# Early-fusion kernel: four bias buffers, and the down-projection's high x high and high x low as one 384-column matmul

## What was changed

Two things. The biases get four buffers instead of two, and those of tile t are loaded at the head of the loads of tile t instead of behind the store, after the loads of tile t+1; loops that went by two tiles go by four. In the down-projection w2's high and low parts lie side by side, so that high x high and high x low are one matmul of 384 columns into two halves of a PSUM bank; low x high is still one of 192 columns into the first half. VectorE adds the bias to the first half, then the second half to that. At the program's start SyncE meets the other engines before it waits for the clearing of the slots instead of after.

```diff
-        w2h = sb("w2h", [128, 2, FJ, C], F32R, stack=m_stack)
-        w2l = sb("w2l", [128, 2, FJ, C], F32R, stack=m_stack)
+        w2 = sb("w2", [128, 2, FJ, 2, C], F32R, stack=m_stack)
+        w2h, w2l = w2[:, :, :, 0, :], w2[:, :, :, 1, :]
+        yhalf = sb("yhalf", [128, 2, C], stack=m_stack)
...
-        b1 = sb("b1", [128, 2, FJ], stack=m_stack)
-        b2 = sb("b2", [128, 2, C], stack=m_stack)
+        b1 = sb("b1", [128, 4, FJ], stack=m_stack)
+        b2 = sb("b2", [128, 4, C], stack=m_stack)
...
+        def fours(eng, lo, hi, body):
+
+            n = (hi - lo) // 4
+            with eng.Fori(0, n) as q:
+                for k in range(4):
+                    body(q * 4 + lo + k, (lo + k) % 4)
+            for s in range(lo + 4 * n, hi):
+                body(s, s % 4)
...
             def load(t, k):
-                if isinstance(t, int) and t == 0:
+                e, r = expert(t), row(t)
+                if not isinstance(t, int) or t >= 3:
+                    sp.wait_ge(*at(tag, "yb", t * SUBS - SUBS))
+                biases_dma(sp, tag, e, k, b1_d, b2_d)
+                first = isinstance(t, int) and t == 0
+                if first:
+                    weights_in(sp, tag, e, w1_d, w2_d, t)
                     sp.wait_ge(*at(tag, "sent", 16 * 2 * NT))
                 sp.wait_ge(*at(tag, "xt", t + 1))
-                sp.dma_start(xraw[:, k, :, :], XS[bass.ds(row(t), SLOTS), :].rearrange("(i p) c -> p i c", p=ST)
-                             ).then_inc(flag(tag, f"x{k}"), 16)
-                weights_in(sp, tag, expert(t), w1_d, w2_d, t)
...
+                sp.dma_start(xraw[:, k % 2, :, :], XS[bass.ds(r, SLOTS), :].rearrange("(i p) c -> p i c", p=ST)
+                             ).then_inc(flag(tag, f"x{k % 2}"), 16)
+                if not first:
+                    weights_in(sp, tag, e, w1_d, w2_d, t)
...
-            def all_three(t, k):
+            def both(t, k):
                 load(t, k)
-                store(t - 3, 1 - k)
-                biases(t - 1, 1 - k)
...
+                store(t - 3, k + 1)
...
                 for j in range(FJ):
-                    for p, (h, w) in enumerate(((hh, w2h), (hh, w2l), (hl, w2h))):
-                        ins = nc.tensor.matmul(PS[0:rows, 4 + (k + i) % 2, 0:C], h[:, k, j, part], w[:, kw, j, :],
-                                               start=(j == 0 and p == 0), stop=(j == FJ - 1 and p == 2))
+                    parts = [(hl, w2h[:, kw, j, :], C), (hh, w2[:, kw, j, :, :].rearrange("p a c -> p (a c)"), 2 * C)]
+                    for h, w, n in parts if j else parts[::-1]:
+                        ins = nc.tensor.matmul(PS[0:rows, 4 + (k + i) % 2, 0:n], h[:, k, j, part], w,
+                                               start=(j == 0 and n == 2 * C), stop=(j == FJ - 1 and n == 2 * C))
                 ins.then_inc(flag(tag, "y"), 1)
...
                     for i in range(SUBS):
                         dve.wait_ge(*at(tag, "y", t * SUBS + i + 1 + 2 * SUBS))
-                        nc.vector.tensor_tensor(ysb[:, kt, i, :], PS[:, 4 + (kt + i) % 2, 0:C], b2[:, kt, :], ALU.add
+                        r = (kt + i) % 2
+                        nc.vector.tensor_tensor(yhalf[:, r, :], PS[:, 4 + r, 0:C], b2[:, kb, :], ALU.add
+                                                ).then_inc(flag(tag, "ya"), 1)
+                        dve.wait_ge(*at(tag, "ya", t * SUBS + i + 1))
+                        nc.vector.tensor_tensor(ysb[:, kt, i, :], PS[:, 4 + r, C:2 * C], yhalf[:, r, :], ALU.add
                                                 ).then_inc(flag(tag, "yb"), 1)
...
+            meet(sp, "sp")
             sp.wait_ge(signal("cleared"), 16 * rows.shape[0])
-            meet(sp, "sp")
```

More of the change, by code:

```diff
@@ L333, in early_fusion @@
                  "raw2": 16 * NTILE, "w1h": NTILE, "w2h": NTILE, "yb": SUBS * NTILE, "xt": NTILE, "up": FJ * NTILE,
-                 "y": SUBS * NTILE, "xhi": NTILE, "xlo": NTILE, "h": FJ * NTILE, "lo": FJ * NTILE, "used": NT, "half": NT}
+                 "y": SUBS * NTILE, "xhi": NTILE, "xlo": NTILE, "ya": SUBS * NTILE, "h": FJ * NTILE, "lo": FJ * NTILE, "used": NT, "half": NT}
         for k in range(2):
             n = (NTILE + 1 - k) // 2
-            FIRST.update({f"b{k}": 48 * n, f"x{k}": 16 * n, f"yst{k}": 16 * n})
+            FIRST.update({f"x{k}": 16 * n, f"yst{k}": 16 * n})
+        FIRST.update({f"b{k}": 48 * ((NTILE + 3 - k) // 4) for k in range(4)})
         FIRST.update({f"yg{r}": 32 * (NT // RING) for r in range(RING)})
@@ L551, in gathered_vector @@
             dve.wait_ge(*at(tag, "used", RING + NT))
[L556 to L562, removed]
+        def fours(eng, lo, hi, body):
[5 more added lines that the diff above has]
+                body(s, s % 4)
         def steps(eng, n, body, unrolled=False):
-            body(-1, 1, True, False, False)
+            body(-1, 3, True, False, False)
             body(0, 0, True, True, False)
@@ L570, in steps @@
                 for s in range(1, n - 1):
-                    body(s, s % 2, True, True, True)
+                    body(s, s % 4, True, True, True)
             else:
-                pairs(eng, 1, n - 1, lambda s, k: body(s, k, True, True, True))
-            body(n - 1, (n - 1) % 2, False, True, True)
-            body(n, n % 2, False, False, True)
+                fours(eng, 1, n - 1, lambda s, k: body(s, k, True, True, True))
+            body(n - 1, (n - 1) % 4, False, True, True)
+            body(n, n % 4, False, False, True)
         def weights_in(sp, tag, e, w1_d, w2_d, t):
@@ L604, in load @@
             def load(t, k):
-                if isinstance(t, int) and t == 0:
+                e, r = expert(t), row(t)
[5 more added lines that the diff above has]
+                    weights_in(sp, tag, e, w1_d, w2_d, t)
                     sp.wait_ge(*at(tag, "sent", 16 * 2 * NT))
                 sp.wait_ge(*at(tag, "xt", t + 1))
-                sp.dma_start(xraw[:, k, :, :], XS[bass.ds(row(t), SLOTS), :].rearrange("(i p) c -> p i c", p=ST)
-                             ).then_inc(flag(tag, f"x{k}"), 16)
-                weights_in(sp, tag, expert(t), w1_d, w2_d, t)
-            def biases(t, k):
-                biases_dma(sp, tag, expert(t), k, b1_d, b2_d)
+                sp.dma_start(xraw[:, k % 2, :, :], XS[bass.ds(r, SLOTS), :].rearrange("(i p) c -> p i c", p=ST)
+                             ).then_inc(flag(tag, f"x{k % 2}"), 16)
+                if not first:
+                    weights_in(sp, tag, e, w1_d, w2_d, t)
             def store(t, k):
+                r = row(t)
                 sp.wait_ge(*at(tag, "yb", t * SUBS + 3 * SUBS))
-                sp.dma_start(XS[bass.ds(row(t), SLOTS), :].rearrange("(i p) c -> p i c", p=ST), ysb[:, k, :, :]
-                             ).then_inc(flag(tag, f"yst{k}"), 16)
-            def all_three(t, k):
+                sp.dma_start(XS[bass.ds(r, SLOTS), :].rearrange("(i p) c -> p i c", p=ST), ysb[:, k % 2, :, :]
+                             ).then_inc(flag(tag, f"yst{k % 2}"), 16)
+            def both(t, k):
                 load(t, k)
-                store(t - 3, 1 - k)
-                biases(t - 1, 1 - k)
[L625 to L630, removed]
+                store(t - 3, k + 1)
+            for t in range(3):
+                load(t, t)
+            fours(sp, 3, NTILE, both)
             for t in range(NTILE - 3, NTILE):
-                store(t, t % 2)
-                if t == NTILE - 3:
-                    biases(NTILE - 1, (NTILE - 1) % 2)
+                store(t, t)
         def split(pool, tag, to, n, raw, hi, lo):
@@ L653, in body @@
                 pool.wait_ge(*at(tag, "up", t * FJ + FJ))
-                split(pool, tag, "w1", t + 1, raw1[:, :, :], w1h[:, k, :, :], w1l[:, k, :, :])
+                split(pool, tag, "w1", t + 1, raw1[:, :, :], w1h[:, k % 2, :, :], w1l[:, k % 2, :, :])
                 pool.wait_ge(*at(tag, "raw2", t * 16 + 16))
                 pool.wait_ge(*at(tag, "y", t * SUBS + SUBS))
-                split(pool, tag, "w2", t + 1, raw2[:, :, :], w2h[:, k, :, :], w2l[:, k, :, :])
-            pairs(pool, 0, NTILE, body)
+                split(pool, tag, "w2", t + 1, raw2[:, :, :], w2h[:, k % 2, :, :], w2l[:, k % 2, :, :])
+            fours(pool, 0, NTILE, body)
         def turn_in(pe, tag, t, k, x, rows):
@@ L700, in body @@
             def body(s, k, lead, cur, lag):
+                k = k % 2
                 if lead:
@@ L735, in body @@
                 if lead:
-                    high_in(act, tag, s + 1, 1 - k, SLOTS)
+                    high_in(act, tag, s + 1, 1 - k % 2, SLOTS)
                 if cur:
-                    act.wait_ge(*at(tag, f"b{k}", (s - k) * 24 + 48))
+                    act.wait_ge(*at(tag, f"b{k}", (s - k) * 12 + 48))
                     settle(act)
-                    hidden(act, tag, s, k, k, SLOTS, func)
+                    hidden(act, tag, s, k % 2, k, SLOTS, func)
             steps(act, NTILE, body)
```

(14 more changed lines are left out.)

## The program it belongs to

```python
def _L0_ffn_ref(x, Wg, W1, b1, W2, b2):          # E = 8 experts, top 2
    probs = jax.nn.softmax(x @ Wg, axis=-1)
    topk_w, topk_idx = jax.lax.top_k(probs, K)
    h = jax.nn.gelu(jnp.einsum('bsh,ehf->bsef', x, W1) + b1, approximate=False)
    expert_out = jnp.einsum('bsef,efh->bseh', h, W2) + b2
    sel = jnp.take_along_axis(expert_out, topk_idx[..., None], axis=2)
    return jnp.einsum('bskh,bsk->bsh', sel, topk_w)

def _L1_ffn_ref(...):                            # the same with relu, and a shared expert:
    sh = jax.nn.relu(xf @ sW1.T + sb1) @ sW2.T + sb2
    out = moe + 0.1 * K * sh
```

## The kernel as it stood

| | |
|---|---|
| time, median of 3 | 6709.75 us (6704.57 to 6725.77) |
| profiled execution | 6687.6 us, span 6685.4 us |
| busy: PE / DVE / ACT / POOL | 3965.9 / 3329.2 / 2807.7 / 1860.2 us |
| mean granted TensorE clock | 0.663 of full speed |
| window 3000 to 3200 us (routed): PE / DVE / ACT / POOL busy of 200 us | 126.74 / 47.62 / 56.47 / 74.83; clock 0.80, DMA share 0.26 |
| window 6404 to 6418 us (shared): PE / DVE / ACT busy of 14 us | 14.00 / 9.50 / 9.42; clock 1.00 |
| token load of a tile (288 KB, 74 times), issue to landing | median 3.0 us |
| second bias add on VectorE, 128 x 192 | median 358 ns |

### Profiler output for the unedited kernel

The page is one execution under the profiler, slowest core; times in us unless marked ns, Lnnn a source line. Parts: engine busy times, 40 slices in busy tenths (PEclk is TensorE's granted clock), DMA queues, the critical chain, the costliest instruction groups (busy, mean ns, idle before and its releaser), DMA issues. The chain is left out here.

```text
span 6685.4 us, 86171 instructions
## 1 busy us (share of the span) xinstructions
PE 3965.9 (59%) x25700; PEld 3081.9 (46%) x25700; DVE 3329.2 (50%) x6842; ACT 2807.7 (42%) x4321; POOL 1860.2 (28%) x1414
## 2 busy tenths in 40 slices
PE   2676677667666404666621777777774316666692
PEld 2254455445445404666521444444443316666682
DVE  2799999999999502222213444444446112222251
ACT  1687778778776202222210333443333112222251
POOL 0033233223222074333354000000000463333363
PEclk8655555555555556777765777777777557777796
DMA  5200000000000012222211000000000122222211
GB/s 206 90 0 0 0 0 0 0 0 0 0 0 0 5 43 94 87 87 87 91 47 35 1 1 1 1 1 1 1 1 3 27 77 88 86 86 86 72 36 46
DMA packets 194596, 248.54 MB, mean 37 GB/s; under 512 B 79146, under 2 KB 155680, under 8 KB 194326
## 3 DMA queue, kind: packets, MB, share of 16 engines
q1 hardware_dynamic: 126838, 210.14, 9.5%
q0 software_dynamic: 67584, 36.09, 2.5%
HBM read 161.52 MB, written 83.39 MB: 37 GB/s over the span
## 5 line engine op out<-in xcount | busy, mean ns | idle before, releaser
L677 PE MATMUL PS<-tokens_pair,w1h 128*128 128x384 f32 (+1 forms) x1620 | 553.9, 400 | 648.4 <-ACT hraw L728 639.0
L1090 POOL TENSOR_SCALAR pb<-ez,pscale,sc 118x708 bf16<-118x708 f32 x576 | 536.2, 932 | 1254.1 <-DVE pscale L1045 720.6
L515 POOL DMA_INDIRECT slots<-context,slot x192 | 315.6, 1644 | 1918.8 <-issue 1918.8
L897 PE MATMUL PS<-qk,qfix 32*118 32x354 bf16 x1152 | 474.6, 518 | 511.6 <-DVE yi L1020 499.2
L753 DVE TENSOR_TENSOR hl<-hraw,hh 128x384 fp32r<-128x384 f32 (+1 forms) x540 | 303.5, 569 | 897.5 <-ACT hraw L728 896.8
L677 PEld LDWEIGHTS PS<-tokens_pair,w1h 128*128 128x128 f32 x1620 | 361.7, 228 | 673.0 <-ACT hraw L728 662.6
L727 ACT ACTIVATE hh<-PS,b 128x384 fp32r<-128x384 f32 (+1 forms) x540 | 321.7, 596 | 784.7 <-DMA b<-in_m_b 743.0
L962 ACT ACTIVATE nfl<-PS,sbias 118x708 int32<-118x708 f32 x576 | 490.4, 851 | 341.3 <-DVE sbias L1013 341.3
L968 ACT ACTIVATE ez<-yi,sc 118x708 int32<-118x708 int32 x576 | 556.1, 965 | 0.0
L1020 DVE SCALAR_TENSOR_TENSOR yi<-PS,sbias,nfl 118x708 int32<-118x708 f32 x576 | 543.3, 943 | 0.9
L1008 DVE TENSOR_REDUCE smax<-PS 118x1 f32<-118x708 f32 x576 | 510.6, 886 | 39.6 <-PE PS L897 39.6
(11 more groups left out here) (259 smaller groups left out, 8473.7 us busy)
## 6 DMA issues: line engine op xcount, KB each, us to landing
raw<-in_m_w SPq DMA_DIRECT2D x75, 768.0 KB, 5.0
raw<-in_m_w SPq DMA_DIRECT2D x75, 576.0 KB, 3.7
slots<-zeros SPq DMA_DIRECT2D x81, 480.0 KB, 11.8
xraw<-slots SPq DMA_DIRECT2D x74, 288.0 KB, 3.0
slots<-ysb SPq DMA_DIRECT2D x74, 288.0 KB, 3.3
b<-in_m_b SPq DMA_DIRECT2D x75, 88.5 KB
pat<-in_patches SPq DMA_DIRECT2D x8, 588.0 KB, 3.6
out<-resid SPq DMA_DIRECT2D x8, 531.0 KB
```

The source lines that it names most:

```text
L677: ins = nc.tensor.matmul(PS[:, (2 * k + j) % 4, 0:n], w, XP[:, k, x, 0:n], start=(i == 0), stop=(i == len(parts) - 1))
L897: ins = nc.tensor.matmul(PS[0:TT, 2 * k + hf, 0:HS], qfix[32 * gi:32 * gi + 32, g, :], qk[32 * gi:32 * gi + 32, 3 + g, hf * HS:(hf + 1) * HS],
L1090: nc.gpsimd.tensor_scalar(pb[:, u % 2, :], ez[:, u % HEADS, :].bitcast(F32), pscale[:, u % HEADS:u % HEADS + 1], sc[0:TT, 14:15], ALU.mult ...
```

## Expected

It took routed steps to be bound by a chain through the DMA queue, with ScalarE waiting for biases. At 13.0 us per step, 74 x 10.75 = 795 us less some for filling gave 5920 us, range 5840 to 6080.

## On the chip

Faster: a run takes 9.6% less time than it did.

The change takes the kernel from 6711.23 us (6704.57 to 6725.77) to 6074.49 us (6054.7 to 6085.4): ratio 0.9045, 95% interval 0.9014 to 0.9076. The profiled executions went from 6685.4 to 6052.9 us.

The account below looks back on a forecast made before the run.

Parts of the forecast that it names:

- the wait goes wholly: Routed steps: with four bias buffers ScalarE's whole wait for biases goes, 23.75 - 10.2 = 13.5 us.
- what bounds the step next: Routed steps, once the bias wait is gone: the token load, no step much under 12.6 us; 13.0 us taken.
- the token load: Routed steps: issued 9.5 us after the start of the step's last matmul, a median of 3.0 us to land.
- an engine that is mostly idle: VectorE, which gets the second add of 0.36 us, three per step; it was said to be mostly idle.
- the point: Whole kernel: the forecast time of 5920 us, from 13.0 us per routed step.
- dearer case: Routed steps: if TensorE's clock stays low behind short idles, steps of 14.7 us would give 6040 us.
- floor: Routed steps: the token load's issue and landing keep a step from being much under 12.6 us.
- the merged down-projection: TensorE: 0.9 us less per step, mostly hidden by the token chain in routed stages; 5 to 14 us in 16 shared steps.

## Review

### Why the time fell by 9.5%, and why the step stopped at 15.2 us and not 13.0

**Main cause.** The time fell because ScalarE no longer waits for bias loads. Before, the biases of a tile stood in the queue behind a weight load that waited for GpSimd's split, and in the middle of the first routed stage ScalarE waited 327.2 / 32 = 10.2 us a step for them; with four buffers they are loaded ahead of their own tile's tokens and weights, and the wait is gone. With that part alone (bias buffers and load order, the old down-projection) the kernel took 6052.28 us against 6701.03, ratio 0.9037 (0.9018 to 0.9055); the whole change has 0.9045 (0.9014 to 0.9076).

**Right: the wait goes wholly.** The prediction took the whole 10.2 us out of a 23.75 us step. No bias wait is left in the trace, and a middle step fell from 23.68 to 15.22 us.

**Wrong: what bounds the step next.** It named the token load (no step much under 12.6 us), put the step at 13.0 us and the time at 5920 us, and called VectorE an engine that is mostly idle. The step measured 15.22 us: 2.2 us more, and 2.2 x 74 = 163 us is about the 154 us by which 6074.49 us lies above the point. The token load was not what held the step (TensorE waited 0.4 us for tokens in 29 steps). VectorE did: its low-part subtraction of the hidden block went from 558 to 1374 ns, VectorE was busy 332.88 of 460 us (109.29 before), and TensorE waited 71.3 / 29 = 2.5 us a step for the output add that VectorE does after the subtractions. That the time still lies inside the range of 5840 to 6080 us is in part luck: two of its four runs, 6083.63 and 6085.4 us, lie above it.

**In part the clock.** The prediction's dearer case was a step of 14.7 us, if TensorE's clock stayed low behind short idles. That happened too, but the idle was the wait for VectorE. In one step the third sub-tile started behind a wait of 1.91 us, ran at a granted clock of 0.51 and took 2911.58 - 2908.27 = 3.3 us; its six blocks of 0.29 us at full clock would be 1.7. Of 28 steps, 13 at a mean granted clock of 0.83 to 0.85 took 15.5 to 15.9 us, and three at 0.98 or 0.99 took 14.3. By these, an estimated 15.2 - 14.3 = 0.9 us of the 2.2 us is the low clock and the rest the wait itself; no run separates the two. Over 2640 to 3000 us the granted clock rose from 0.78 to 0.91 with the change, and to 0.95 with the raw hidden block in PSUM (the kernel of the next paragraph), while TensorE was busy 223.11, 300.27 and 320.87 of the 360 us.

**Why the subtraction is longer.** It reads two operands from SBUF, and now runs while GpSimd splits the next weights. In the trace each stretched subtraction (1.56, 1.82, 3.85 us) ends 0.4 us after a GpSimd instruction ends, and the next one takes 0.55 us. Before, the bias wait kept the two apart: in the step of the earlier trace rows, ScalarE's first block behind the wait started at 3065.93 us, and GpSimd's last split had ended at 3059.64 + 3.42 = 3063.06:

```profile
3059.64 3.42 POOL L643 TENSOR_TENSOR w1l<-raw,w1h 128x1536 fp32r<-128x1536 f32 x1 [0.18 <-POOL w1h L640]
```

With the raw block kept in PSUM, so that the subtraction has only one SBUF operand, and all loads, splits and matmuls as they were (TensorE then waits for the subtraction before it reuses the bank), it took 558 ns beside the same splits, a step 13.21 us, and the kernel 5924.02 us, ratio 0.8841 (0.8816 to 0.8866). The mean step and the time are close to the prediction's 13.0 and 5920 us, and there the token load is indeed a wait (39.1 us in about 28 steps). Its floor did not hold, though: 13 of 27 steps took 11.0 to 12.0 us, and TensorE worked through one of 11.0 us without a pause; the other 14 took 13.3 to 17.2. So the agreement is one of means, and partly luck.

The Trainium skill, "SBUF — State Buffer", section "Who interferes with whom", states that a VectorE instruction with two SBUF inputs contends with a GpSimd instruction that reads SBUF, that one with at most one SBUF input (outside VectorE's two-port modes) does not, and that this contention is an exclusive lock. The traces agree on all three: 1374 ns on average with two SBUF operands, 558 ns with one, and one subtraction per GpSimd instruction while blocked. Read against the timeline before, this would have pointed at the collision, if not at its size: the splits of GpSimd lie in the first 9 us of a step (3054.05 to 3063.06 us), just where the hidden block would move.

**Right in kind, off in size: the merged down-projection.** The prediction gave it 0.9 us of TensorE time per step, mostly hidden in the routed stages, and 5 to 14 us in the shared stage. In the whole change it is worth nothing that these runs can tell (0.9037 without it, 0.9045 with it), and the shared stage gained 3.1 us. What it saves on TensorE ends in a longer wait for VectorE (2.5 us a step with it, 1.5 without). Put alone into the kernel before, it gained 1.5% (6602.42 us, ratio 0.9853, 0.9831 to 0.9876), since there the down matmuls stood in the chain behind the bias wait, in part at a granted clock of 0.50. So the two halves of the change do not add up: 98.6 us alone, none behind the other half.

**Not seen: the heads of the stages.** The change also loads the first tile's weights before the wait for the scatter. From the start of the last scatter to the first output add, the two stages lost 52.2 + 46.6 us before and 38.4 + 36.7 after, 23.7 us less. This is read from the traces; it was not run alone. Nor was the reordered meeting at the program's start: routed stages, their heads and the shared stage (598.8 + 23.7 + 3.1) leave 6.9 of the 632.5 us between the profiled executions for it and for all the rest.

### What to carry to other kernels

A wait that keeps two engines apart in time also keeps them from colliding; before taking it away, lay the work that will move on the timeline of the other engines, and check whether VectorE instructions with two SBUF operands will fall beside GpSimd's. Such a collision shows as a longer busy time and not as a wait, so compare mean durations of the same shape before and after. Count what follows the wait, too: here TensorE's matmuls behind most waits of 2 to 3 us ran for a while at half the clock. In this kernel ScalarE could write an intermediate back to the PSUM bank that it had just read, which took one SBUF operand off VectorE.

### What the runs showed of the hardware that was not expected

- VectorE 128 x 384 subtraction with two SBUF operands: 558 ns alone, up to 3.87 us beside GpSimd's splits (mean 1374 ns). GpSimd pays as well: its 128 x 1536 cast took 1803 ns instead of 1470.
- Writing ScalarE's activation back to the PSUM bank that it reads was not slower: 581 ns on average against 615 ns for the write to SBUF.
- At a granted clock of 0.50, one matmul of 384 columns and one of 192 start 0.54 us apart per pair, three of 192 columns 0.64; at full clock 0.29 and 0.33. The merge saves more at the low clock.
- TensorE's clock fell behind most of its short waits for VectorE, but not behind all: of 28 waits of 1.7 to 3.0 us in the kernel after, 23 were followed by a mean granted clock of 0.50 to 0.74 over the next 3 us, and five by 1.00.
